# Frequency tables in two transform steps, stored in two parts, with the set-up inside the stage

**Profile.** How to read it: one execution, slowest core, us unless ns; L and a number is a source line. 1 busy time by engine, 2 the same in 40 slices (tenths; PEclk the granted TensorE clock), 3 DMA queues, 4 the chain that set the end, 5 groups by cost and what they waited for, 6 DMA issues and landing times. The chain is left out here.

```text
span 1273.2 us, 12924 instructions; the slowest of 8 cores (1262.8 to 1273.2 us)
## 1 busy us (share of the span) xinstructions
PE 1040.0 (82%) x4498; PEld 673.0 (53%) x4498; DVE 1009.1 (79%) x1414; ACT 767.1 (60%) x866; POOL 420.5 (33%) x355
## 2 busy tenths in 40 slices
PE   2856048899898989898898989852999999987996
PEld 2846025565555556565555555521454444447886
DVE  1578949999999999999999999952678888753443
ACT  0667836666767767666767667620367766774442
POOL 0155741313132221313131222301344444434775
PEclk9888568999999999999999999985899999997998
DMA  5768790214252052421522324019678877617997
GB/s 162 256 232 308 293 345 19 91 66 128 108 160 108 17 177 107 123 91 71 177 91 92 103 108 129 31 47 202 149 174 193 184 181 171 153 44 179 327 323 230
DMA packets 121071, 195.67 MB, mean 154 GB/s; under 512 B 3844, under 2 KB 96926, under 8 KB 113054
## 3 DMA queue, kind: packets, MB, share of 16 engines
q1 hardware_dynamic: 121006, 194.84, 51.1%
HBM read 122.73 MB, written 72.09 MB: 153 GB/s over the span
## 5 line engine op out<-in xcount | busy, mean ns | idle before, releaser
L999 PE MATMUL pC<-xn,tp 112*128 112x512 f32 x512 | 233.4, 610 | 0.0
L834 POOL TENSOR_TENSOR tmp<-fi 128x512 f32<-128x512 f32 x32 | 40.7, 1271 | 495.4 <-DVE n L812 483.0
L1184 POOL TENSOR_SCALAR xn<-xg,rstd_x,nmr_x 112x1024 f32<-112x1024 f32 (+1 forms) x128 | 105.8, 846 | 198.7 <-PE pC L999 114.2
L999 PEld LDWEIGHTS pC<-xn,tp 112*128 112x128 f32 x512 | 96.3, 194 | 108.8 <-issue 106.0
L622 PE MATMUL pZ<-n,nident 128*128 128x512 f32 x192 | 97.2, 616 | 61.0 <-DVE n L811 61.0
L711 ACT ACTIVATE tmp<-tmp 128x512 f32<-128x512 f32 x128 | 77.2, 626 | 100.3 <-POOL tmp L837 99.3
L593 PE MATMUL pZ<-first,xnT 128*128 128x256 f32 x512 | 133.8, 384 | 0.0
L1153 DVE TENSOR_TENSOR hs<-zt,pC 64x512 f32<-64x512 f32 x128 | 86.8, 678 | 30.1 <-ACT zt L1044 27.5
L691 ACT ACTIVATE fi<-pZ 128x1024 f32<-128x1024 f32 x64 | 65.6, 1024 | 73.7 <-PE pZ L593 73.3
L593 PEld LDWEIGHTS pZ<-first,xnT 128*128 128x128 f32 x512 | 99.2, 194 | 20.0 <-issue 0.6
L1044 ACT ACTIVATE zt<-pC 64x512 f32<-64x512 f32 x128 | 75.8, 593 | 53.2 <-PE pC L999 44.0
(11 more groups left out here) (149 smaller groups left out, 2329.6 us busy)
## 6 DMA issues: line engine op xcount, KB each, us to landing
xg<-x SPq DMA_DIRECT2D x32, 896.0 KB, 8.0
tabs<-tabs SPq DMA_DIRECT2D x8, 2560.0 KB, 12.4
stage<-tabs SPq DMA_DIRECT2D x16, 1280.0 KB, 8.0
stage<-in_x SPq DMA_DIRECT2D x8, 2048.0 KB, 12.2
stage<-in_x SPq DMA_DIRECT2D x16, 1024.0 KB, 9.7
x<-ot SPq DMA_DIRECT2D x8, 2048.0 KB
x1t<-x1n SPq DMA_DIRECT2D x32, 512.0 KB, 10.2
out_y<-x1t SPq DMA_DIRECT2D x32, 512.0 KB, 8.1
```

The lines of the kernel that those rows point to most:

```text
L999: last = pe.matmul(pC[c // 2 % NPS][:, c % 2, :, :], tp[g % NTP][:, cc, dist, :], xn[g % 2][:, cc, :, :, dist:dist + K], start=dist == 0, ...
L1184: p.tensor_scalar(view(dst[:, 0, b, 0, to:to + 1], [K + 1, BLK], [BLK * B * (K + 1), CG], [1, k1 - k0]), src[:, :, b, :, k0:k1], rstd[0:KI ...
```

**Timings so far.**

- time, median of 3 runs: 1279.92 us
- the profiled execution: 1275.29 us, its span 1273.2 us
- PE busy: 1040.0 us (82%)
- DVE busy: 1009.1 us (79%)
- ACT busy: 767.1 us (60%)
- POOL busy: 420.5 us (33%)
- mean transfer rate: 154 GB/s
- set-up and first stage: up to about 174 us of the span

**Computes.**

```python
def _L0_conv_ref(x_ri, Wf, bf, Wi, bi, Wd, bd, A_real, A_imag, B_real, B_imag):
    ...
    A_f = _pad_and_fft(A_real, A_imag, h, w, k)      # 7x7 in the middle of 128x128, then fft2
    B_f = _pad_and_fft(B_real, B_imag, h, w, k)
    ...
    mag = jnp.sqrt(Ar ** 2 + Ai ** 2 + 1e-08)
    scale = 0.95 * jax.nn.sigmoid(mag) / (mag + 1e-08)
    Ar = Ar * scale
    Ai = Ai * scale
    ...
    def step(h_state, _):
        h_r, h_i = h_state
        Ah_r = Ar * h_r - Ai * h_i
        Ah_i = Ar * h_i + Ai * h_r
        return ((fg_r * Ah_r + inp_r, fg_i * Ah_i + inp_i), None)
...
x = x + _L0_conv_ref(_gn(x), ...)
x = x + _L1_conv_ref(_gn(x), ...)
```

**Change tried.** The tables come from two matmul steps instead of one. First the taps are transformed along the columns for all image columns at once, in 16 products of 98 x 256 whose result (112 rows: 8 blocks x 7 taps x 2) is evicted to SBUF by ScalarE and VectorE. Then each chunk of 4 columns is two products of 512 columns with a basis of 112 rows that picks the block. Only two small bases are loaded, once. The three A tables and the two B tables have buffers and stores of their own (5 and 3 buffers). The set-up is no block of its own: its loads and VectorE steps stand inside the stage. The square of the scale, the refinement (`newton`) and the store come one turn earlier in the loops, and the waits for the tables in `layer0` are placed later or let the last block out.

```diff
-TBUFS = 5
+TA, TB = 5, 3
+ATAB = 3
...
+def wait_tables(eng, tab_out, blocks=(TBLOCKS, TBLOCKS)):
+
+    for signals, n in zip(tab_out, blocks):
+        for i in range(min(len(signals), n)):
+            eng.wait_ge(signals[i], 16 * len(range(i, n, len(signals))))
...
-        NQ1, NSG = 3, 3
-        IMG, BAS = XU * FULL, TBW * H
-        assert 2 * IMG + BAS + N <= STAGE
+        NQ1, NSG, NIMG = 3, 3, 2
+        IMG = XU * FULL
+        KT, KW = 2 * TAPS * TAPS, 2 * TAPS * TBLOCKS
+        WB = TBW * KW
+        assert 2 * IMG + WB + TBLOCKS * H <= STAGE
+        a_out, b_out = tab_out
+        wbasis = s["stage"][0:KT, 2 * IMG:2 * IMG + WB].rearrange("p (w m) -> p w m", m=KW)
+        hbasis = s["stage"][0:KW, 2 * IMG + WB:2 * IMG + WB + TBLOCKS * H].rearrange("p (j h) -> p j h", h=H)
         img = [s["stage"][:, i * IMG:(i + 1) * IMG] for i in range(2)]
-        basis = [s["stage"][0:2 * TAPS * TAPS, 2 * IMG:2 * IMG + BAS].rearrange("p (w h) -> p w h", h=H),
-                 sb("basis1", [2 * TAPS * TAPS, TBW, H])]
-
-        tab = {i % TBUFS: sb(f"tabs{i % TBUFS}", [P, NBLK, NTAB, HALF]) for i in range(TBLOCKS - TBUFS, TBLOCKS - 2)}
-        q1 = [s["stage"][:, 2 * IMG + BAS:2 * IMG + BAS + N]] + [sb(f"q1_{i}", [P, N]) for i in range(1, NQ1)]
+        kmw = sb("kmw", [KW, TBW, 4 * CH])
+        q1 = [sb(f"q1_{i}", [P, N]) for i in range(NQ1)]
         sg = [sb(f"sg{i}", [P, N]) for i in range(NSG)]
         mag, r0 = ([sb(f"{n}{i}", [P, N]) for i in range(2)] for n in ("mag", "r0"))
-        tab |= {i % TBUFS: sb(f"tabs{i % TBUFS}", [P, NBLK, NTAB, HALF]) for i in range(TBLOCKS - 2, TBLOCKS)}
...
+        btab = [sb(f"btab{i}", [P, NBLK, NTAB - ATAB, HALF]) for i in range(TB)]
+        atab = {j % TA: sb(f"atab{j % TA}", [P, NBLK, ATAB, HALF]) for j in range(TBLOCKS - TA, TBLOCKS)}
...
             def load_x(i):
-                if i >= 2:
-                    sp.wait_ge(counted, (i - 1) * XC)
+                if i >= NIMG:
+                    sp.wait_ge(counted, (i - NIMG + 1) * XC)
                 b, part = divmod(i, XPARTS)
                 src = d["x"][b, part * XU:(part + 1) * XU].rearrange("j c n -> c j n")
-                sp.dma_start(img[i % 2].rearrange("p (j n) -> p j n", j=XU), src).then_inc(img_in[i % 2], 16)
-
-            def store(j):
+                sp.dma_start(img[i % NIMG].rearrange("p (j n) -> p j n", j=XU), src).then_inc(img_in[i % NIMG], 16)
+
+            def store_b(j):
+                sp.wait_ge(ev_b, TCH * (j + 1))
+                sp.dma_start(tabs[:, j * NBLK:(j + 1) * NBLK, ATAB:NTAB, :], btab[j % TB][:, :, :, :]).then_inc(b_out[j % TB], 16)
+
+            def store_a(j):
                 sp.wait_ge(scaled, scaled_by(j))
                 if j + 1 == TBLOCKS:
                     sp.wait_ge(dve_t, TBLOCKS * V_T + 1)
-                sp.dma_start(tabs[:, j * NBLK:(j + 1) * NBLK, :, :], tab[j % TBUFS][:, :, :, :]).then_inc(tab_out[j % TBUFS], 16)
-
-            for i in range(2):
-                load_basis(i)
-            for i in range(2):
-                load_x(i)
-            load_basis(2)
-            for j in range(TBLOCKS + 3):
-                if j + 3 < TBLOCKS:
-                    load_basis(j + 3)
+                sp.dma_start(tabs[:, j * NBLK:(j + 1) * NBLK, 0:ATAB, :], atab[j % TA][:, :, :, :]).then_inc(a_out[j % TA], 16)
+
+            sp.dma_start(kmraw, d["km"]).then_inc(km_in, 16)
+            sp.dma_start(kmsign, d["km_sign"]).then_inc(km_in, 16)
+            sp.dma_start(wbasis, d["wbasis"]).then_inc(wb_in, 16)
+            sp.dma_start(hbasis, d["hbasis"]).then_inc(wb_in, 16)
+            load_x(0)
+            load_x(1)
+            sp.dma_start(raw, d["biases"].rearrange("o (a c) -> o a c", a=3)).then_inc(consts_in, 16)
+            sp.dma_start(s["b_o"][:, :], dram(d["b_out"], 0, [0, P], [1, C])).then_inc(consts_in, 16)
+            sp.dma_start(s["kept"][:, :], d["kept"]).then_inc(consts_in, 16)
+            sp.dma_start(s["first"][:, :], d["first"]).then_inc(consts_in, 16)
+            for j in range(TBLOCKS + 2):
+                if j == 2:
+                    sp.wait_ge(setup_steps, SETUP)
+                    sp.dma_start(s["b_parts"][0:3, :], parts[:, :, :, :].rearrange("p k a c -> p k (a c)")).then_inc(placed, 16)
+                if j < TBLOCKS:
+                    store_b(j)
+                if 1 <= j <= PARTS - NIMG:
+                    load_x(j + NIMG - 1)
                 if j == TBLOCKS:
 
                     sp.wait_ge(counted, PARTS * XC)
                     sp.wait_ge(pe_t, TBLOCKS * TCH)
                     sp.dma_start(staged_x(s, 0), units_of_x(d["x"], 0)).then_inc(x_in[0], 16)
-                    wait_tables(sp, tab_out, 1)
+                    wait_tables(sp, tab_out, (1, 1))
                     sp.dma_start(staged_tab(s, 0), tabs[:, 0, :, :]).then_inc(t_in[0], 16)
-                if j >= 3:
-                    store(j - 3)
-                if j + 2 < TBLOCKS:
-                    load_x(j + 2)
+                if j >= 2:
+                    store_a(j - 2)
+            sp.wait_ge(placed, 16)
...
         def _(pe):
+            pe.wait_ge(wb_in, 32)
+            pe.wait_ge(setup_steps, SETUP_FIRST)
+            for n in range(TBW // TW):
+                for w in range(TW):
+                    last = pe.matmul(weighted(n)[:, w * 4 * CH:(w + 1) * 4 * CH], wbasis[:, n * TW + w, :], s["km"][:, :], start=True, stop=True)
+                last.then_inc(pe_w, 1)
+            pe.wait_ge(kw_a, 2)
+            pe.wait_ge(kw_v, 2)
             for j in range(TBLOCKS):
-                pe.wait_ge(basis_in[j % 2], (j // 2 + 1) * 16)
                 for c in range(TCH):
                     n = j * TCH + c
                     if n >= NPT:
                         pe.wait_ge(ev_a, n - NPT + 1)
                         pe.wait_ge(ev_b, n - NPT + 1)
-                    for w in range(TW):
-                        for i in range(2):
-                            last = pe.matmul(pt[n % NPT][:, i, w, :], basis[j % 2][:, c * TW + w, :], s["km"][:, 2 * i * CH:2 * (i + 1) * CH],
-                                             start=True, stop=True)
+                    for i in range(2):
+                        last = pe.matmul(pt[n % NPT][:, i, :, :], hbasis[:, j, :], kmw[:, c * TW:(c + 1) * TW, i * 2 * CH:(i + 1) * 2 * CH], start=True, stop=True)
                     last.then_inc(pe_t, 1)
             pe.wait_ge(ev_a, TBLOCKS * TCH)
+            pe.wait_ge(ev_b, TBLOCKS * TCH)
+            pe.wait_ge(consts_in, 64)
             stats.tensor(pe)
...
+                if j == NSG - 1:
+                    act.wait_ge(setup_steps, SETUP)
                 step(sg[j % NSG][:, :], m, ACT.Tanh, scale=0.5)
 
             def scale2(j):
                 act.wait_ge(dve_t, (j + 1) * V_T)
-                step(of(tab[j % TBUFS], 2), blocks(sg[j % NSG]), ACT.Square)
-
+                step(of(atab[j % TA], 2), blocks(sg[j % NSG]), ACT.Square)
+
+            for n in range(0, TBW // TW, 2):
+                act.wait_ge(pe_w, n + 1)
+                act.activation(flat(kmw[:, n * TW:(n + 1) * TW, :]), weighted(n), ACT.Copy).then_inc(kw_a, 1)
+            act.wait_ge(setup_steps, SETUP_FIRST)
             take(0, range(TCH))
-            for j in range(TBLOCKS + 3):
-                if 3 <= j:
-                    scale2(j - 3)
+            for j in range(TBLOCKS + 2):
+                if 2 <= j:
+                    scale2(j - 2)
...
             def take(j):
-                if j >= TBUFS:
-                    v.wait_ge(tab_out[j % TBUFS], (j // TBUFS) * 16)
+                if j >= TB:
+                    v.wait_ge(b_out[j % TB], (j // TB) * 16)
                 for c in range(TCH):
                     n = j * TCH + c
                     v.wait_ge(pe_t, n + 1)
 
-                    v.tensor_scalar(chunk(tab[j % TBUFS], 3, c), products(n, 2), 0.1, None, ALU.mult).then_inc(ev_b, 1)
+                    v.tensor_scalar(chunk(btab[j % TB], c), products(n, 1), 0.1, None, ALU.mult).then_inc(ev_b, 1)
...
+            setup(v.memset(s["ones"][:, :], 1.0))
+            setup(v.memset(s["b_parts"][:, :], 0.0))
+            setup(v.memset(s["half"][:, :], 0.5))
+            setup(v.memset(s["eps8"][:, :], 1e-8))
+            setup(v.memset(s["ln_fold"][:, :], float(np.log(FOLD))))
+            setup(v.memset(s["scale_o"][:, :], 1.0 - 2.0 ** -8))
+            setup(v.memset(s["bias_o"][:, :], 1e-6 * (1.0 - 2.0 ** -8)))
+            v.wait_ge(km_in, 32)
+            setup(v.tensor_tensor(s["km"][:, :], kmraw, kmsign, ALU.mult))
+            assert n_setup[0] == SETUP_FIRST
+            for n in range(1, TBW // TW, 2):
+                v.wait_ge(pe_w, n + 1)
+                v.tensor_copy(flat(kmw[:, n * TW:(n + 1) * TW, :]), weighted(n)).then_inc(kw_v, 1)
             take(0)
             for j in range(TBLOCKS):
                 if j + 1 < TBLOCKS:
                     take(j + 1)
-                if j >= 2:
-                    newton(j - 2)
```

(135 more changed lines are left out.)

**Outcome.** New time over old: 0.9915, so faster.

The changed kernel takes 1267.96 us (median, 1266.86 to 1271.55) against 1279.77 us measured beside it. The ratio is 0.9915, with a 95% interval from 0.989 to 0.994: about 11 us less, of 1280. In the profiled execution the eight cores need 1252.8 to 1265.4 us instead of 1262.8 to 1273.2.

What follows compares the result with a forecast made beforehand. In the first stage, where no engine is full, a closed ScalarE-VectorE loop (15.4 us a block) was to set the pace, DMA nearly equal at 14.8; 20 us saved, 4 to 7 given back, near 14 net: 1266 us, range 1257 to 1274.

Steps and rivals of the forecast that it cites:

- the set-up moved into the stage: Start of the first stage: set-up and its wait for all constants no longer stand ahead; first table eviction near 18 us.
- the refinement one turn earlier: First stage: the first refinement, now one turn earlier, ends near 48 us, after counting and bias set-up end near 36 us.
- the third, cheaper products: Table transform, first stage: a chunk takes two products of 512 columns, 1.2 us, instead of eight small ones at 318 ns.
- All gain comes ahead of the main loop and reaches the end in full: The change acts only in the first stage; the next opens behind it, so the saving reaches the end in full.
- The first eviction at 18 us instead of 26, the first refinement ended at 48 us instead of 68: 20 us saved: Start of the first stage: earlier set-up, less data before the first basis and cheaper chunks gain 20 us.
- A closed loop of ScalarE and VectorE at 15.4 us a block gives back 4 to 7 us: First stage, per block: squaring the scale right after its refinement ties both engines together; seventh refinement at 140 to 143 us.
- Transfers bound the block at nearly the same 14.8 us: First stage, DMA: 2.1 MB of image and 2.6 MB of tables per block at 318 GB/s take 14.8 us.
- The tail 1 us longer: End of the first stage: the tail of statistics and last block stays, perhaps 1 us longer.
- The way to slower: First stage: closed loop and transfers hold each other up, 20 us a block, 1291 us in all; chance of slower 0.07.

**Why the prediction was right, and where its terms were off.**

The main cause of the gain, which is 0.9915 of the time before, is that the table work starts earlier, and the largest part of that is the merged set-up. On the mean core the first refinement ended at 56.3 us instead of 67.3, and the main loop opened at 163.4 us instead of 172.1; the blocks between them came no faster (14.8 us each instead of 14.6). In the changed kernel with the set-up alone put back ahead, the first refinement ended and the main loop opened 9.2 us later on the mean core, and the ratio was 0.9964; the mean core then needed 1270.8 us, as before the change (1270.9).

The second part is the order one turn earlier, which brings the first refinement forward and takes away the waits for table stores. On the old kernel the merged set-up alone gave 0.9955 and the earlier order alone 0.9943; the two together gave 0.991, the whole gain, without the two-step transform and without separate buffers. So the transform, which gives the change its name, is not what made it faster: with the one-step transform alone put back the changed kernel took 0.9911 of the time before. With the order alone put back it took 0.9896, so in the changed kernel the order isn't needed for the total. Either the tables in two parts or the lower traffic stands in for it there; which of them is not shown. Differences of 1 or 2 us among these last kernels aren't settled: each opening is from one execution, and the intervals are some 0.0025 to either side.

The forecast was 1266 us, 14 us less than before; the kernel takes 1268, 11 to 12 less. The direction, the place of the gain and two of its reasons were right, the set-up moved into the stage and the refinement one turn earlier; the third, cheaper products, was not. That the size came so near is in part luck, as two errors offset each other. Step by step:

- **All gain comes ahead of the main loop and reaches the end in full.** Right, within 2 us. From its opening to the end it was 1099.2 us before and 1100.9 after, each on the slowest core.
- **The first eviction at 18 us instead of 26, the first refinement ended at 48 us instead of 68: 20 us saved.** About twice too much. It was 24.3 and 57.4 us: 10.7 saved on the cores compared. Of the 9.4 us that were missed, 6.3 lie ahead of the first eviction. The forecast gave the 16 column products and their evictions no price. The bases arrived at 11.1 us, the products then took 9.8 us, and TensorE waited another 1.4 us for the last eviction of their results:

```profile
11.11 9.79 PE L292 MATMUL pt<-km,stage 98*112 98x256 f32 x32 [11.11 <-DMA stage<-in_hbasis]
```

```profile
17.56 1.23 DVE L422 COPY kmw<-pt 112x1024 f32<-112x1024 f32 x1 [13.04 <-PE pt L292]
20.95 1.23 DVE L422 COPY kmw<-pt 112x1024 f32<-112x1024 f32 x1 [2.16 <-PE pt L292]
```

  The first eight products took 6.4 us and the last eight 3.4. In the kernel before, too, TensorE started slowly: its first chunk took 3.8 us, the second 2.9 and the later ones 1.79. The trace has no clock record before 16.5 us here and before 28.3 us there, so why isn't shown. Another 2.7 us are the product of 512 columns: it was put at 0.6 us, the mean of one record of the trace, and a chunk of two products at 1.2 us. Such a product leaves two records: 64 products show as 128. Evictions follow each other at 24.31, 26.02, 27.74 us, 1.72 us a chunk:

```profile
L303 PE MATMUL pt<-kmw,stage 112*128 112x512 f32 x128 | 69.4, 701 | 26.6 <-ACT atab L324 21.0 <-DVE btab L398 4.2 <-DVE kmw L422 1.4
```

```profile
26.02 0.69 DVE L398 TENSOR_SCALAR btab<-pt 128x512 f32<-128x512 f32 x1 [1.03 <-PE pt L303]
27.74 0.69 DVE L398 TENSOR_SCALAR btab<-pt 128x512 f32<-128x512 f32 x1 [1.02 <-PE pt L303]
```

  Before, eight products of 128 columns took 1.79 us, as these evictions show:

```profile
30.83 0.69 DVE L405 TENSOR_SCALAR tabs<-pt 128x512 f32<-128x512 f32 x1 [1.09 <-PE pt L324]
32.62 0.69 DVE L405 TENSOR_SCALAR tabs<-pt 128x512 f32<-128x512 f32 x1 [1.10 <-PE pt L324]
```

  Both are 1024 columns per chunk, so wide products saved 4%, and the column step in front of them costs more than that saves at the start: with the one-step transform put back, evictions began at 12 to 14 us and the first refinement ended at 53.4 us on the mean core instead of 56.3. The last 0.4 us are the count and the bias steps (9.5 us instead of 8) less the rest up to the refinement (10.9 instead of 12).
- **A closed loop of ScalarE and VectorE at 15.4 us a block gives back 4 to 7 us.** The mechanism was right, and the loop took 15.04 us; the terms given for it add up to 15.6, not 15.4. But the six turns to the seventh refinement took 88.7 us after and 88.6 before, so nothing was given back: five turns took 15.04 us and the last one, which has no evictions, 13.6. This error offset about half of the 9.4 us missed at the start.
- **Transfers bound the block at nearly the same 14.8 us.** Right as a bound: their engines were always busy from 70 to 130 us, with no wait. With the old basis traffic put back in the changed kernel some cores did wait: TensorE up to 12.1 us for one basis, VectorE up to 7.5 us in all for image parts.
- **The tail 1 us longer.** Right: from the end of the seventh refinement to the main loop it was 17.3 us before and 18.4 after.
- **Left out: the cores.** The sum was read from one core. Before, the openings were 165.8 to 177.8 us over the cores, after 161.9 to 164.5; the last core gained 13.3 us, the mean one 8.7. Over the whole span the slowest core stood 7.0 to 8.3 us above the mean before and 5.1 after, which adds 2 to 3 us to the gain and stood in no term.

The way to slower (loop and transfers hold each other up at 20 us a block) did not come: neither engine of the loop waited for a transfer.

**What to carry to other kernels.**

Price a product by the distance between results that follow each other in the trace, columns per us, not by the mean of one record. Fewer and wider products saved only 4% here, where the narrow ones were already issued back to back. Where buffers are freed by stores that stand in one ordered queue, part of an earlier start is eaten by longer waits for them (2.5 of 7.4 us here): look at the stores as well. Take one part out at a time, and also put the parts on one by one: here the part that named the change turned out to be worth nothing in the total. And look at all cores, as the slowest one is what is measured: where the loop of two engines set the pace the main loop opened 2.6 to 3.2 us apart over the cores, and where engines waited for stores or for a basis 8.6 to 12.0 us apart.

**What the runs showed of the hardware.**

- A 32-bit product of 512 columns took 0.86 us (1.72 us for two) at a granted clock of 1.00, 2.4 GHz: about 2060 cycles, four a column. The Trainium skill, page "FP8 and Floating Point Precision", section "TensorE Precision Notes", says that true FP32 takes 4 passes through the array; the trace agrees, though it shows two records per product and not four.
- VectorE and GpSimd stood in each other's way in the kernel before. Both work on SBUF: GpSimd began an addition at 97.16 us, and a VectorE operation with two inputs that began at 97.28 took 3.33 us instead of 1.23, until 1.1 us after GpSimd's end:

```profile
97.16 2.37 POOL L441 TENSOR_TENSOR q<-q,tabs 128x1024 f32<-128x1024 f32 x1 [9.21 <-ACT tabs L335]
97.28 3.33 DVE L413 SCALAR_TENSOR_TENSOR mag<-mag,r 128x1024 f32<-128x1024 f32 x1
```

  The Trainium skill, page "SBUF — State Buffer", section "SBUF: two separate sides", calls it an exclusive lock, held for the whole instruction by whoever starts first. The rows agree, and so does the other case: at 138.44 us VectorE began first and took 1.21 us, and GpSimd's operation from 138.47 on took 3.36 us instead of 2.35. In the changed kernel GpSimd is idle in the refinements, waiting for them, and in the closed loop each of the three operations takes 1.22 or 1.23 us. That comes with the order, as it shows with the order alone too. It frees about 2 us a block of VectorE's time; whether it shortens the stage isn't shown.
- From 70 to 130 us the transfer engines were busy all the time at 289 to 328 GB/s, and neither VectorE nor ScalarE waited for a transfer on any core.
